# Reordering one attention step of a two-stage kernel on ScalarE and TensorE

## The chip, the cores and the metric

The kernel runs on one core of one Trainium2 chip. The metric is the device time of one execution in microseconds (us). The core has five engines that run their own instruction streams side by side: TensorE (PE, matrix products and transposes), VectorE (DVE), ScalarE (ACT), GpSimd (POOL) and SyncE (SP, which here only issues DMAs). They wait for one another through semaphores.

## The reference

The input `x` is (16, 512, 1024), the context the same. Two blocks follow one another. The first, the attention block, is a long convolution with a gate; the second is a mixture of experts.

```python
kv = einsum('bhil,bhjl->bijhl', k_, v_)            # k = v = context, head_dim 8, H = 64
y = irfft(rfft(kv, 2 * L) * rfft(ssm_kernel, 2 * L))[..., :L]   # causal convolution along L
out = einsum('bijhl,bhil->bjhl', y + kv * D, q_)   # q = layernorm(x)
x = x + tanh(g_xattn) * out
x = x + tanh(g_ffn) * experts(layernorm(x))        # 1 shared, 7 routed, top 2
```

The change is in the first block only.

## The kernel before, in words

`gated_conv` does the first block in 64 steps, one for each group `h` of eight rows; `experts` does the second. `steady` (L241) writes out the first four steps and the last two and puts the others in a loop of two steps a turn, the same on every engine. Each engine has its own function `step(h, u, ahead, back, back2)`, and the order of the calls in it is the order of the engine's work; it is written by hand. `h + 1` marks work for the next step, `h - 1` and `h - 2` work left from the steps before.

The convolution is a product of blocks of a Toeplitz matrix (`tz`, and `sz` for sums of blocks in the second half) with the products of keys, 36 pairs a head, in high and low parts (`kv_hi`, `kv_lo`), so that each block takes three matmuls of 288 columns (L690 to L692). A step of TensorE has eight parts `conv(h, u, 0)` to `conv(h, u, 7)` with 6, 12, 18, 24, 18, 30, 24 and 36 matmuls, and two parts `shared` with 12 each, which serve the second half. Even parts write the PSUM buffer `psY0`, odd ones `psY1`; part n waits until ScalarE has copied part n - 2 out (`conv_out`). Part 4 also waits for the `sz` filters and for `minus_v`, ScalarE's copy of the shared part with its sign turned. Part 0 and part 4 wait for `kv_lo`, which an adding DMA from GpSimd's queue completes (`add_low`), after ScalarE's `high` and `minus_high` have made `kv_hi` and minus `kv_hi`.

Between these parts stand blocks of four transposes of 128 x 128: `turn_x` (the normalized x, `xhat`, into `psQ`), `turn_o` (the gated result into `psO`), `turn_z` (the norm of the new x, `z`, into `psZ`), each in halves 0 and 1, and the small `gates` and `sum_gates`.

The chain around `z` runs over all engines. `turn_o(h-1, 1)` feeds VectorE's `residual(h-1, ..., 1)` (L621), which adds x, takes the statistics (L550) and aggregates them (L555); GpSimd's `roots(1, h-1)` makes mean and inverse deviation in three instructions of one column (L344, L345, L347); ScalarE's `normal_x1(h-1)` (L461) makes `z`, which SyncE stores (`store_z`), and which `turn_z(h-1, 0)` and, a step later, `turn_z(h-1, 1)` turn; ScalarE's `columns` (L470) copies them out. `roots(0, h)` is the same for `xhat`. VectorE's next work behind the statistics is `multiply(h, u, 0)` (L593 to L599), then `differences(h+1)` (L567). `pairs` (L638, L641) makes the key products and needs both parts of `kx`, made by `keys` (L384) and `keys_on` (L389).

SyncE's queue in a step: `load_sums(h)` (the `sz` filters, when the last step's eighth part is done), `load_filter(h+1)`, `load_keys(h+2)`, `store_zT(h-2)`, `store_x1(h-1)`, `load_x(h+1)`, `store_z(h-1)`.

Of the kernel before, what the change touches and what calls it, by code (L numbers as in the profile page):

```python
# [102 lines left out]
def gated_conv(nc, x, xT, cT, g_xattn, gate_w, expert_bias, filt_hi, filt_lo, z_d, zT_d, logit_d, out):  # L103
# [13 lines left out]
    H = S // HD  # L117
# [35 lines left out]
    with ExitStack() as ctx:  # L153
# [221 lines left out]
        def _(act):  # L375
# [88 lines left out]
            def columns(h, half):  # L464

                act.wait_ge(z_turned, 2 * h + half + 1)
                if half == 0:
                    wait(act, zT_out, 16 * h)
                    wait(act, parts_done, h)
                nc.scalar.activation(zT[:, half * G:(half + 1) * G, :].rearrange("p t n -> p (t n)"), psZ[:, :],  # L470
                                     ACT.Copy).then_inc(zT_set, 1)
# [19 lines left out]
            def step(h, u, ahead, back, back2):  # L491
                more = not (isinstance(h, int) and h >= H - 2)
                if ahead:
                    squares(h + 1, 0)
                conv_out(h, 0)
                if back2:
                    columns(h - 2, 0)
                conv_out(h, 1)
                if ahead:
                    high(h + 1, 1 - u, 0)  # L500
                if back2:
                    columns(h - 2, 1)
                conv_out(h, 2)
                if ahead:
                    minus_high(h + 1, 1 - u, 0)
                conv_out(h, 3)
                minus_v(h, 0, 0)
                minus_v(h, 0, 1)
                if back2:
                    gate_parts(h - 2)  # L510
                normal_x(h, u)
                if ahead:
                    squares(h + 1, 1)
                conv_out(h, 4)
                queries(h, u, 0)
                queries(h, u, 1)
                if more:
                    keys(h + 2)
                conv_out(h, 5)
                minus_v(h, 1, 0)  # L520
                minus_v(h, 1, 1)
                if more:
                    keys_on(h + 2)
                if ahead:
                    high(h + 1, 1 - u, 1)
                conv_out(h, 6)
                if ahead:
                    minus_high(h + 1, 1 - u, 1)
                if back:
                    normal_x1(h - 1)  # L530
                if ahead:
                    high_u(h + 1)
                conv_out(h, 7)

            steady(act, step)
            columns(H - 2, 0)
            columns(H - 2, 1)
            gate_parts(H - 2)
            normal_x1(H - 1)
# [146 lines left out]
        def _(pe):  # L686
# [88 lines left out]
            pe.wait_ge(const, 48)  # L775

            def step(h, u, ahead, back, back2):

                def turnings():
                    turn_x(h, 1)  # L780
                    if back:
                        turn_o(h - 1, 1)

                conv(h, u, 0)
                conv(h, u, 1)
                if back:
                    turn_o(h - 1, 0)
                if back2:
                    turn_z(h - 2, 1)
                conv(h, u, 2)  # L790
                conv(h, u, 3)
                if back2:
                    gates(h - 2)
                shared(h, u, 0)
                conv(h, u, 4)
                if back2:
                    sum_gates(h - 2)
                turn_x(h, 0)
                conv(h, u, 5, turnings)
                shared(h, u, 1)  # L800
                conv(h, u, 6)
                conv(h, u, 7)
                if back:
                    turn_z(h - 1, 0)

            steady(pe, step)
            turn_o(H - 1, 0)
# [967 lines left out]
```

## Time and profile before

| what | us |
|---|---|
| three runs | 4357.41, 4362.18, 4363.16 (median 4362.18) |
| the profiled execution's own time | 4357.41 |
| its span, first to last instruction | 4355.6 |
| PE busy | 4130.0 (95%) |
| PEld busy (weight loads beside PE) | 3766.7 (86%) |
| DVE busy | 2608.2 (60%) |
| ACT busy | 1898.5 (44%) |
| POOL busy | 997.7 (23%) |

The busy time is a sum over the whole span. The attention stage ends at about 2048 us, the experts fill the rest. Matmuls are pipelined, so one's duration is over twice the distance from its start to the next one's; for the work done, the distances count.

### The profile page before, as it was taken

The page shows a single profiled execution, that of the slowest core. Times are in us where ns is not written, and L with a number is a line of the kernel's source. Part 1 is how long each engine was busy: PE and PEld are TensorE (multiplying, and loading weights), DVE is VectorE, ACT ScalarE, POOL GpSimd, SP SyncE. Part 2 cuts the span into 40 slices and gives each one's busy share as a digit, 9 for nine tenths or more (in the row PEclk, how much of TensorE's full clock was granted, in tenths as well). Part 3 has the DMA queues.
Part 4 walks back from the last instruction along what each step waited for, and adds up shares of the span by engine and source line. Part 5 has one row for each costly group of instructions (what it writes and reads, how often), then busy time and mean ns, then how long its engine had stood idle before and what let it go on. Part 6 is the DMA issues. An engine that isn't in the chain of part 4 may idle for free.

```text
span 4355.6 us, 71272 instructions
## 1 busy us (share of the span) xinstructions
PE 4130.0 (95%) x25930; PEld 3766.7 (86%) x25930; DVE 2608.2 (60%) x2980; ACT 1898.5 (44%) x2451; POOL 997.7 (23%) x1200
## 2 busy tenths in 40 slices
PE   6999999999999999996899999999999999999997
PEld 6899999999999999996688888888888988988986
DVE  6899999999999999996434441222323332333331
ACT  6777777777777777774211111111112211121120
POOL 1232322232322332331000014451001211211111
PEclk9999999999999999998899999999999999999999
DMA  7878888878888888886532333423433443344332
GB/s 167 207 192 217 204 220 198 214 196 218 198 217 196 217 197 213 198 218 160 72 116 72 102 89 106 116 83 93 120 108 97 92 102 97 82 111 97 78 96 49
DMA packets 280375, 634.14 MB, mean 146 GB/s; under 512 B 45840, under 2 KB 111866, under 8 KB 280246
## 3 DMA queue, kind: packets, MB, share of 16 engines
q1 hardware_dynamic: 218582, 413.89, 31.6%
q0 software_dynamic: 61664, 218.41, 26.7%
q8 instruction: 95, 1.56, 0.1%
q14 instruction: 34, 0.28, 0.0%
HBM read 311.03 MB, written 170.16 MB: 110 GB/s over the span
## 4 chain that ended last, share of the span: by engine, by line
PE 48%; DMA 2%; DVE 1%; issue 1%; ACT 0%; SPq 0%; POOL 0%; DVEq 0%; POOLq 0%; ACTq 0%
PE moe_ps L1644 11%; PE moe_ps L1645 11%; PE moe_ps L1646 11%; PE moe_ps L1662 5%; PE moe_ps L1663 5%; PE moe_ps L1664 5%; PE moe_psT L1633 1%; DMA out<-moe_y,moe_add_i 1%; DVE moe_zl L1542 1%; DMA moe_y<-out 0%; ACT moe_zh L1314 0%; DMA out<-moe_y 0%; DVE moe_hid L1555 0%; DVE moe_y L1569 0%; DMA moe_zin<-zT_d 0%
## 5 line engine op out<-in xcount | busy, mean ns | idle before, releaser
L1644 PE MATMUL moe_ps<-moe_zh,moe_w1h 128*128 128x512 f32 (+2 forms) x2368 | 861.7, 364 | 36.9 <-DVE moe_zl L1542 22.9
L1645 PE MATMUL moe_ps<-moe_zl,moe_w1h 128*128 128x512 f32 (+2 forms) x2368 | 859.3, 363 | 0.0
L1646 PE MATMUL moe_ps<-moe_zh,moe_w1l 128*128 128x512 f32 (+2 forms) x2368 | 857.4, 362 | 0.0
L690 PE MATMUL att_psY<-att_kv_hi,att_tz_hi 128*128 128x288 f32 x2560 | 767.3, 300 | 40.2 <-DMA att_kv_lo<-att_kv 39.9
L692 PE MATMUL att_psY<-att_kv_hi,att_tz_lo 128*128 128x288 f32 x2560 | 756.0, 295 | 0.0
L691 PE MATMUL att_psY<-att_kv_lo,att_tz_hi 128*128 128x288 f32 x2560 | 755.6, 295 | 0.0
L1555 DVE TENSOR_TENSOR moe_hid<-moe_ps,moe_act_s 128x512 f32<-128x512 f32 (+2 forms) x148 | 91.6, 619 | 893.5 <-PE moe_ps L1646 869.5
L1644 PEld LDWEIGHTS moe_ps<-moe_zh,moe_w1h 128*128 128x128 f32 x2368 | 446.6, 189 | 89.8 <-issue 38.3
L690 PEld LDWEIGHTS att_psY<-att_kv_hi,att_tz_hi 128*128 128x128 f32 x2560 | 482.6, 189 | 41.2 <-issue 40.5
L1646 PEld LDWEIGHTS moe_ps<-moe_zh,moe_w1l 128*128 128x128 f32 x2368 | 447.9, 189 | 51.5
L1645 PEld LDWEIGHTS moe_ps<-moe_zl,moe_w1h 128*128 128x128 f32 x2368 | 447.2, 189 | 51.1 <-issue 0.2
L691 PEld LDWEIGHTS att_psY<-att_kv_lo,att_tz_hi 128*128 128x128 f32 x2560 | 482.7, 189 | 0.0
L692 PEld LDWEIGHTS att_psY<-att_kv_hi,att_tz_lo 128*128 128x128 f32 x2560 | 482.1, 188 | 0.0
L1662 PE MATMUL moe_ps<-moe_w2h,moe_hh 128*117 128x512 f32 (+1 forms) x1072 | 428.2, 399 | 10.8 <-DVE moe_y L1569 7.9
L429 ACT ACTIVATE att_y<-att_psY 128x576 f32<-128x576 f32 x512 | 332.7, 650 | 225.9 <-PE att_psY L692 219.8
L1663 PE MATMUL moe_ps<-moe_w2l,moe_hh 128*117 128x512 f32 (+1 forms) x1072 | 420.1, 392 | 0.0
L1664 PE MATMUL moe_ps<-moe_w2h,moe_hl 128*117 128x512 f32 (+1 forms) x1072 | 420.0, 392 | 0.0
L690 PE MATMUL att_psY<-att_kv_hi,att_sz_hi 128*128 128x288 f32 x1024 | 323.1, 316 | 98.0 <-DMA att_sz_lo<-filt_lo 92.4
L1326 ACT ACTIVATE moe_act_s<-moe_ps 128x512 f32<-128x512 f32 (+2 forms) x148 | 79.9, 540 | 766.9 <-PE moe_ps L1646 766.9
L1331 ACT ACTIVATE moe_hh<-moe_hid 128x512 fp32r<-128x512 f32 (+2 forms) x148 | 85.1, 575 | 712.1 <-DVE moe_hid L1555 712.1
L344 POOL TENSOR_TENSOR att_root<-att_mv,att_eps 128x1 f32<-128x1 f32 x128 | 154.2, 1205 | 1044.1 <-DVE att_mv L555 1028.8
L692 PE MATMUL att_psY<-att_kv_hi,att_sz_lo 128*128 128x288 f32 x1024 | 303.4, 296 | 0.0
(188 smaller groups left out, 7911.6 us busy)
## 6 DMA issues: line engine op xcount, KB each, us to landing
att_kv_lo<-att_kv POOLq DMA_DIRECT2D x128, 1152.0 KB, 13.4
att_kT<-in_cT SPq DMA_DIRECT2D x64, 512.0 KB, 12.8
att_xn<-in_x SPq DMA_DIRECT2D x64, 512.0 KB, 5.8
out<-att_x SPq DMA_DIRECT2D x64, 512.0 KB, 4.8
z_d<-att_z SPq DMA_DIRECT2D x64, 512.0 KB, 8.4
zT_d<-att_zT SPq DMA_DIRECT2D x64, 512.0 KB, 15.1
moe_zin<-zT_d SPq DMA_DIRECT2D x64, 512.0 KB, 5.0
moe_y<-out SPq DMA_DIRECT2D x128, 256.0 KB, 4.0
```

The costliest lines, as they stand in the source:

```text
L344: link(nc.gpsimd.tensor_tensor(root[k][:, 0:1], mv[k][:, 1:2], eps[:, :], ALU.add), 1)
L429: nc.scalar.activation(y[a // G][:, a % G].rearrange("p (c b) i -> p c (b i)", c=2), psY[n % 2][:, :, 0:NB * PAIRS], ACT.Copy).then_inc(y_ ...
L690: nc.tensor.matmul(acc, w_hi[:, cols], x_hi, start=start, stop=False, skip_group_check=True)
L691: nc.tensor.matmul(acc, w_hi[:, cols], x_lo, start=False, stop=False, skip_group_check=True)
L692: return nc.tensor.matmul(acc, w_lo[:, cols], x_hi, start=False, stop=stop, skip_group_check=True)
L1555: nc.vector.tensor_tensor(hid[:, 0:w], ps1[j % 2][:, 0, 0:w], act_s[:, 0:w], ALU.mult).then_inc(gated, 1)
L1644: nc.tensor.matmul(acc, w1h[:, c, cols], zh[:, c, 0:w], start=(c == 0), stop=False)
L1645: nc.tensor.matmul(acc, w1h[:, c, cols], zl[:, c, 0:w], start=False, stop=False)
L1646: last = nc.tensor.matmul(acc, w1l[:, c, cols], zh[:, c, 0:w], start=False, stop=(c == C - 1))
L1662: nc.tensor.matmul(acc, hh[grp.u][:, f, rows], w2h[:, f, cols], start=(f == 0), stop=False)
L1663: nc.tensor.matmul(acc, hh[grp.u][:, f, rows], w2l[:, f, cols], start=False, stop=False)
L1664: last = nc.tensor.matmul(acc, hl[grp.u][:, f, rows], w2h[:, f, cols], start=False, stop=(f == FC - 1))
```

## The change

ScalarE's and TensorE's `step` are written in another order. On ScalarE, in the order of a step: `high(h+1, ..., 0)` goes ahead of conv_out 1; `columns(h, 0)` leaves the start of the step two later for the end of the step one later; `normal_x` goes ahead of conv_out 3 and `queries(h, u, 0)` behind the first pair of `minus_v`; `high(h+1, ..., 1)` goes ahead of conv_out 5; `normal_x1(h-1)` goes ahead of `minus_high(h+1, ..., 1)`, and so of conv_out 6 (it stood behind both); `keys` and `keys_on` go to both sides of conv_out 7. On TensorE `turn_x(h, 0)` goes ahead of conv 4, `turn_x(h, 1)` ahead of conv 5 (from between its halves), and `turn_z(h-1, 0)` ahead of conv 7. VectorE, GpSimd and SyncE keep their order.

```diff
@@ -493,47 +493,46 @@
                 if ahead:
                     squares(h + 1, 0)
                 conv_out(h, 0)
-                if back2:
-                    columns(h - 2, 0)
-                conv_out(h, 1)
                 if ahead:
                     high(h + 1, 1 - u, 0)
+                conv_out(h, 1)
                 if back2:
                     columns(h - 2, 1)
                 conv_out(h, 2)
                 if ahead:
                     minus_high(h + 1, 1 - u, 0)
+                normal_x(h, u)
                 conv_out(h, 3)
                 minus_v(h, 0, 0)
                 minus_v(h, 0, 1)
+                queries(h, u, 0)
                 if back2:
                     gate_parts(h - 2)
-                normal_x(h, u)
                 if ahead:
                     squares(h + 1, 1)
                 conv_out(h, 4)
-                queries(h, u, 0)
                 queries(h, u, 1)
-                if more:
-                    keys(h + 2)
+                if ahead:
+                    high(h + 1, 1 - u, 1)
                 conv_out(h, 5)
                 minus_v(h, 1, 0)
                 minus_v(h, 1, 1)
-                if more:
-                    keys_on(h + 2)
-                if ahead:
-                    high(h + 1, 1 - u, 1)
-                conv_out(h, 6)
-                if ahead:
-                    minus_high(h + 1, 1 - u, 1)
                 if back:
                     normal_x1(h - 1)
                 if ahead:
+                    minus_high(h + 1, 1 - u, 1)
+                conv_out(h, 6)
+                if ahead:
                     high_u(h + 1)
+                if back:
+                    columns(h - 1, 0)
+                if more:
+                    keys(h + 2)
                 conv_out(h, 7)
+                if more:
+                    keys_on(h + 2)
 
             steady(act, step)
-            columns(H - 2, 0)
             columns(H - 2, 1)
@@ -775,12 +774,6 @@
             def step(h, u, ahead, back, back2):
-
-                def turnings():
-                    turn_x(h, 1)
-                    if back:
-                        turn_o(h - 1, 1)
-
...
@@ -792,16 +785,17 @@
                 shared(h, u, 0)
+                turn_x(h, 0)
                 conv(h, u, 4)
                 if back2:
                     sum_gates(h - 2)
-                turn_x(h, 0)
-                conv(h, u, 5, turnings)
+                turn_x(h, 1)
+                conv(h, u, 5, (lambda: turn_o(h - 1, 1)) if back else None)
                 shared(h, u, 1)
                 conv(h, u, 6)
-                conv(h, u, 7)
                 if back:
                     turn_z(h - 1, 0)
+                conv(h, u, 7)
```

The end of a step on ScalarE, before (step 3, the last that is written out; L384 is `keys`, L429 `conv_out`, L437 `minus_v`, L389 `keys_on`, L406 `high`, L412 `minus_high`, L461 `normal_x1`, L420 `high_u`):

```order
L384 ACTIVATE att_kx<-att_kT 128x128x8
L429 ACTIVATE att_y<-att_psY 128x576
L437 ACTIVATE att_psY<-att_psY 128x288 x2
L389 ACTIVATE att_kx<-att_kT 128x128x3
L406 ACTIVATE att_kv_hi<-att_kv 128x2304
L429 ACTIVATE att_y<-att_psY 128x576
L412 ACTIVATE att_kv_lo<-att_kv_hi 128x2304
L461 ACTIVATE att_z<-att_x,att_root 128x1024
L420 ACTIVATE att_u_hi<-att_diff 128x1152
L429 ACTIVATE att_y<-att_psY 128x576
```

And now, the same stretch of the changed kernel (L470 is `columns`):

```order
L406 ACTIVATE att_kv_hi<-att_kv 128x2304
L429 ACTIVATE att_y<-att_psY 128x576
L437 ACTIVATE att_psY<-att_psY 128x288 x2
L461 ACTIVATE att_z<-att_x,att_root 128x1024
L412 ACTIVATE att_kv_lo<-att_kv_hi 128x2304
L429 ACTIVATE att_y<-att_psY 128x576
L420 ACTIVATE att_u_hi<-att_diff 128x1152
L470 ACTIVATE att_zT<-att_psZ 128x512
L384 ACTIVATE att_kx<-att_kT 128x128x8
L429 ACTIVATE att_y<-att_psY 128x576
L389 ACTIVATE att_kx<-att_kT 128x128x3
```

The instruction that makes `z` has moved ahead of `minus_high` and of conv_out 6, and the turned `z` is copied out within the same step.

On TensorE, the end of conv 7, `turn_z` and the start of the next step's conv 0, before:

```order
L690 MATMUL att_psY<-att_kv_hi,att_tz_hi 128x288
L691 MATMUL att_psY<-att_kv_lo,att_tz_hi 128x288
L692 MATMUL att_psY<-att_kv_hi,att_tz_lo 128x288
L756 MATMUL att_psZ<-att_ident,att_z 128x128 x4
L690 MATMUL att_psY<-att_kv_hi,att_tz_hi 128x288
L691 MATMUL att_psY<-att_kv_lo,att_tz_hi 128x288
L692 MATMUL att_psY<-att_kv_hi,att_tz_lo 128x288
```

Now `turn_z` (L755 of the changed kernel) stands between the end of conv 6 and the start of conv 7, which begins with a block of `sz`:

```order
L689 MATMUL att_psY<-att_kv_hi,att_tz_hi 128x288
L690 MATMUL att_psY<-att_kv_lo,att_tz_hi 128x288
L691 MATMUL att_psY<-att_kv_hi,att_tz_lo 128x288
L755 MATMUL att_psZ<-att_ident,att_z 128x128 x4
L689 MATMUL att_psY<-att_kv_hi,att_sz_hi 128x288
L690 MATMUL att_psY<-att_kv_lo,att_sz_hi 128x288
L691 MATMUL att_psY<-att_kv_hi,att_sz_lo 128x288
```

The four transposes of `z` are 36 matmuls earlier in the order.

## Rows read from the trace of the kernel before

**Rows 1.** Busy time by stretch: PE, PEld, DVE, ACT, POOL; granted clock, DMA share, GB/s.
```profile
800.00:1100.00 300.00, 285.87 (x2261) 279.64 (x2260) 278.43 (x280) 227.80 (x291) 90.78 (x76) 0.99 0.82 205
```

**Rows 2.** Who waited for whom, PE, 100 to 2000: us in total, times, longest.
```profile
PE att_psY L690 <- DMA att_sz_lo<-filt_lo: 91.0, 58, 3.0
...
PE att_psZ L756 <- ACT att_z L461: 0.4, 2, 0.3
```

**Rows 3.** Timeline, PE, step 31: start us, duration us, engine, line, operation [idle before].
```profile
1001.99 0.60 PE L756 MATMUL att_psZ<-att_ident,att_z 128*128 128x128 f32 x4
1002.34 0.38 PE L690 MATMUL att_psY<-att_kv_hi,att_tz_hi 128*128 128x288 f32 x1
...
1013.49 0.29 PE L692 MATMUL att_psY<-att_u_hi,att_tz_lo 128*128 128x288 f32 x1
1015.33 0.39 PE L690 MATMUL att_psY<-att_kv_hi,att_sz_hi 128*128 128x288 f32 x1 [1.55 <-DMA att_sz_lo<-filt_lo]
...
1021.19 0.38 PE L690 MATMUL att_psY<-att_kv_hi,att_sz_hi 128*128 128x288 f32 x1
...
1028.15 0.29 PE L690 MATMUL att_psY<-att_kv_hi,att_sz_hi 128*128 128x288 f32 x1
...
1032.92 0.60 PE L756 MATMUL att_psZ<-att_ident,att_z 128*128 128x128 f32 x4
```

**Rows 4.** DMA, 1033 to 1046 (share in 40 slices, issues) and 1001 to 1033.
```profile
DMA  0999787999979699978899999998998897899989
DMA packets 820, 2.70 MB, mean 207 GB/s; under 512 B 70, under 2 KB 70, under 8 KB 820
att_sz_lo<-filt_lo SPq DMA_DIRECT2D x1, 320.0 KB, 12.5
...
z_d<-att_z SPq DMA_DIRECT2D x2, 512.0 KB, 8.4
```

**Rows 5.** Timeline, DVE, step 31: pairs, residual, first product, differences.
```profile
1004.14 1.75 DVE L638 TENSOR_TENSOR att_kv<-att_kx 128x1536 f32<-128x1536 f32 x1
...
1021.47 0.75 DVE L621 SCALAR_TENSOR_TENSOR att_x<-att_psO,att_tg,att_xn 128x512 f32<-128x512 f32 x1 [1.08 <-PE att_psO L748]
...
1023.40 2.29 DVE L593 TENSOR_TENSOR att_prod<-att_y,att_qx 128x2048 f32<-128x2048 f32 x1
...
1028.10 1.35 DVE L567 TENSOR_TENSOR att_diff<-att_kv 128x1152 f32<-128x1152 f32 x1
```

**Rows 6.** Timeline, POOL: step 22 (one row), then step 31.
```profile
743.11 0.18 POOL L344 TENSOR_TENSOR att_root<-att_mv,att_eps 128x1 f32<-128x1 f32 x1 [10.42 <-DVE att_mv L555]
...
1007.88 0.19 POOL L344 TENSOR_TENSOR att_root<-att_mv,att_eps 128x1 f32<-128x1 f32 x1 [5.96 <-DVE att_mv L555]
...
1008.91 0.27 POOL L347 TENSOR_SCALAR att_root<-att_mv,att_root 128x1 f32<-128x1 f32 x1 [0.21 <-POOL att_root L345]
...
1023.40 2.34 POOL L344 TENSOR_TENSOR att_root<-att_mv,att_eps 128x1 f32<-128x1 f32 x1 [10.16 <-DVE att_mv L555]
...
1028.00 1.51 POOL L347 TENSOR_SCALAR att_root<-att_mv,att_root 128x1 f32<-128x1 f32 x1 [0.21 <-POOL att_root L345]
```

**Rows 7.** Timeline, ACT, step 31 and the end of step 30.
```profile
1001.11 1.16 ACT L420 ACTIVATE att_u_hi<-att_diff 128x1152 fp32r<-128x1152 f32 x1
1002.18 0.65 ACT L429 ACTIVATE att_y<-att_psY 128x576 f32<-128x576 f32 x1
...
1003.96 0.59 ACT L470 ACTIVATE att_zT<-att_psZ 128x512 f32<-128x512 f32 x1
...
1006.26 2.13 ACT L406 ACTIVATE att_kv_hi<-att_kv 128x2304 fp32r<-128x2304 f32 x1 [0.60 <-DVE att_kv L641]
...
1022.67 1.14 ACT L384 ACTIVATE att_kx<-att_kT 128x1024 f32<-128x1024 f32 x1 [0.75 <-DMA att_kT<-in_cT]
...
1025.37 0.62 ACT L389 ACTIVATE att_kx<-att_kT 128x384 f32<-128x384 f32 x1
...
1030.91 1.24 ACT L461 ACTIVATE att_z<-att_x,att_root 128x1024 f32<-128x1024 f32 x1
```

## The prediction

> All times are microseconds. Step 31 of the 64 attention steps stands for the others; the clock of the working below is that of its rows.
>
> **What bounds the kernel now.** I first read the busy shares by stretch: in the attention stage TensorE is busy 286 of 300 us, at a granted clock of 0.99, which is the upper of its two levels [rows 1]. So the stage goes at TensorE's pace plus its waits, and only what makes TensorE wait, or stop waiting, can move the time. Then the table of who waited for whom: in the stage TensorE's own waits are 91.0 us for the second-half filter `sz_lo`, 58 times, and next to nothing for `z` (0.4 us, twice) [rows 2]. Then the timeline of one step, to place these waits. The end of conv 7 of the step before is the start of `turn_z`, 1001.99, and conv 7 of this step ends at 1032.92: a period of 30.93. From 1001.99 the work runs without a break to the last matmul of `shared(h, 0)`, 1013.49 plus the 0.13 from one start to the next in a full row of matmuls (conv 7 is 36 of them in 4.77, from 1028.15 to 1032.92), so 1013.62: 11.63 of work. Conv 4 starts at 1015.33, which is 1.71 later (1.55 counted idle, for `sz_lo`) [rows 3]. From there it is 17.59 of work to the end of conv 7.
>
> The filters `sz` are asked for when conv 7 of the last step ends, and take 12.5 from issue to landing; the DMA engines are nine tenths busy in that stretch, with the adding DMA and the 512 KB store of `z` (8.4 to land) in it too [rows 4]. So conv 4 starts 13.34 after conv 7's end (1015.33 - 1001.99) whatever TensorE does in between, down to its 11.63 of work.
>
> **The change on TensorE.** No matmul is added or removed. `turn_x(h, 0)` goes from behind conv 4 to ahead of it and `turn_z(h-1, 0)` from behind conv 7 to ahead of it. A turn of four transposes costs 0.35 (1001.99 to 1002.34) [rows 3]. So the work between conv 7's end and conv 4 stays 11.63 (less one turn, plus one), and conv 4 to conv 7's end stays 17.59. `turn_x(h, 1)` moves from between the halves of conv 5 to ahead of it, which costs nothing either way. These moves are worth 0 in themselves; what counts is what each turn now waits for.
>
> **The new wait: turn_z ahead of conv 7.** It needs `z`, and `z` hangs on this chain. `turn_o(h-1, 1)` inside conv 5 ends at 1021.19; VectorE's residual starts at 1021.47, having waited 1.08 for just that; statistics follow; POOL's three small instructions run one after the other from 1023.40, the third from 1028.00 to 1029.51 [rows 3, 5, 6]. From turn_o's end to the roots that is 8.32. ScalarE's `normal_x1` then takes 1.24 [rows 7], plus an estimated 0.1 to hand over: `z` is there 9.66 after turn_o's end. TensorE's work from turn_o's end to the start of conv 7 is 1028.15 - 1021.19 = 6.96. So TensorE now waits 9.66 - 6.96 = 2.70 in every step, plus 0.1 to start. Before, `turn_z` came 4.77 (conv 7) later, and that covered it: `z` was set at 1030.91 + 1.24 = 1032.15, `turn_z` went at 1032.92 [rows 3, 7].
>
> Why POOL is slow here, and whether it will stay so, decides the case. The same three instructions for the other norm run from 1007.88 to 1009.18, 1.30 in all; here each ends when a VectorE product ends: the first at 1025.74 beside the product of 1023.40 + 2.29 = 1025.69, the third at 1029.51 beside the difference of 1028.10 + 1.35 = 1029.45 [rows 5, 6]. VectorE's own order is unchanged: `multiply(h, 0)` still follows the statistics at once, and its inputs (the fourth conv result and the queries) are ready some 7 us earlier. So the 6.1 on POOL stays. The Trainium skill, SBUF — State Buffer, "Who interferes with whom", states that a VectorE instruction with two SBUF inputs blocks a GpSimd instruction that reads SBUF for its whole length. The rows agree: POOL's ends follow VectorE's; by that rule the wait is the 2.70 above. Were the slowness POOL's own chance of the moment, 1.30 in place of 6.1 would leave no wait; that is the first rival below.
>
> **What else is moved on ScalarE.** (a) `normal_x1` now stands ahead of `minus_high`, conv_out 6, `high_u`, a `columns`, `keys` and conv_out 7. ScalarE reaches it early and waits for the roots, with all these queued behind. After `z` they take, up to conv_out 7, 2.13 (`minus_high`, of the size of `high`) + 0.65 + 1.16 + 0.59 + 1.14, less an estimated 0.1 of overlap each, about 5.2 [rows 7]; TensorE meanwhile does turn_z and conv 7, 0.35 + 4.77 = 5.1. So conv_out 7 is about 0.1 late: it is hidden, and only because TensorE is late too. (b) `keys_on` is now behind conv_out 7, and VectorE's `pairs(h+1, 0)` needs it: conv_out 7 ends 0.84 after conv 7's end (1002.18 + 0.65), `keys_on` 0.6 later, `pairs` takes 2.1 (1004.14 until the `high` that waited for it starts, 1006.26), so it ends at about 3.5. ScalarE's `high` (2.13) then stands ahead of conv_out 1 in place of behind it: 3.55 to 5.7, conv_out 1 until 6.3. Conv 3 wants that bank after convs 0 to 2, 36 matmuls or 4.8, and two turns, 0.7, with 0.2 for the changes between them: 5.7 [rows 3, 5, 7]. That is a new wait of about 0.55 at conv 3, but it lies in the 1.71 that TensorE waits for the filters anyway; uncovered it would cost 0.55. (c) `normal_x` (of `normal_x1`'s size, 1.24) ahead of conv_out 3: from 6.3 on, 0.59 + 0.65 + 2.13 + 1.24 + 0.65 less overlaps puts the end of conv_out 3 near 11.0; the first `minus_v` behind it is a small copy, and conv 4 wants it at 12.2: hidden. (d) `keys(h+2)` late in the step no longer waits for its load; that wait was ScalarE's, off the path: 0. (e) `high(h+1, 1)` before conv_out 5: it needs `pairs(h+1, 1)`, with which VectorE was through by 1021.47 - 1.08 = 1020.39, 18.4 from the start of the count, and now some 0.7 earlier; so it ends near 19.8. Conv 5's second half ends at 12.4 + 5.5 + 2.0 = 19.9 (15 matmuls): 0, with little to spare [rows 5].
>
> **The DMA stretch.** The store of `z` now leaves some 5 us before conv 7's end (it was 0.8), and the adding DMA's `minus_high` ends about 3.2 before it, where it was 1.9. So the filters meet less traffic. Bounds for the start of conv 4 after conv 7's end: 11.63 + 0.55 = 12.2 if they land in time, 13.34 if nothing gets better. I take 12.4, near the lower bound, since the 512 KB of `z` at the 207 GB/s of that stretch are about 2.5 us of its capacity [rows 4].
>
> **Sum.** New period: 12.4 (to conv 4) + 5.51 (conv 4 to turn_o's end: 1021.19 - 1015.33, less the 0.35 of turn_x) + 9.66 (to `z`) + 0.1 + 0.35 (turn_z) + 4.77 (conv 7) = 32.79. Against 30.93 that is +1.86 a step. 63 steps have a `normal_x1`, so +117. On the profiled execution's own 4357.4 this gives 4474.6. The runs shown have their median at 4362.2, 4.8 above that execution, so a median may lie at either; I say 4475. The expert stage has no edit: 0.
>
> **Rivals.**
> 1. POOL's roots are quick in the new order (1.3, not 6.1). Then `z` is there 4.9 after turn_o's end, before TensorE needs it, and the period is 12.2 to 13.34 plus 17.59, so 29.8 to 30.93: 4286 to 4357. For it: the 1.30 of the other norm. Against it: the unchanged VectorE order. It decides from the point where POOL's three take under 3.4 (6.1 less 2.7). Chance 0.07.
> 2. POOL's first instruction gets in ahead of VectorE's product. It did so at 743.11, where it took 0.18 in place of 2.34 [rows 6]. By the product's end the second is then free too, so one product less is waited out; I take 1.6 as saved, leaving a wait of 1.2 and a period of 31.2, so +16, or +4 with filters that land at once: 4361 to 4374. The same section of the Trainium skill says that whichever instruction starts first holds the port pair; by that rule a small shift of the start could do this in many steps. Chance 0.06, as both start at the same times relative to each other as before.
> 3. The filters don't come earlier, because the adding DMA and the `zT` store crowd them. Period 13.34 + 5.51 + 9.66 + 5.22 = 33.73, +2.8 a step: 4534. For it: they were always the last to land. Against it: less traffic. Chance 0.12.
>
> My forecast has the remaining 0.75. Slower by over 0.2% (the least that a measurement of this kernel can tell from no change): the forecast and rival 3, 0.87, with a little of rival 2, 0.88. Faster: 0.06, most of rival 1. Same: 0.06, the rest of both. The range of the forecast: a wait for `z` 0.9 shorter gives 60, the unimproved filters give 177; so 4417 to 4535. That leaves rivals 1 and 2 outside, about 0.13.
>
> **What would show it.** In the profile of the changed kernel the table of waits should have TensorE waiting at `psZ` for `att_z` about 63 times for some 2.8 each, 170 to 180 in all; the wait for `sz_lo` smaller than 91; ScalarE waiting 3 to 4 at `att_z` for POOL's third instruction; POOL's first instruction of the second norm still 2.3 long; and an attention stage longer by about 117. The forecast is wrong if POOL's second norm takes 1.3, or if `psZ` shows no wait.

## The result and the profile after

The changed kernel takes 4534.5 us (median of 4 runs, 4532.8 to 4537.8), the kernel before, run beside it, 4362.7: a ratio of 1.0392, 95% interval 1.0372 to 1.0411. The profiled execution has a span of 4537.6 us, 182 more than before. The attention stage ends at 2234 us in place of 2048, so all of the loss lies there.

Who waited for whom in the stage, as in [rows 2], here from 100 to 2150 (us in total, times, longest):

```profile
ACT att_z L461 <- POOL att_root L347: 245.4, 60, 6.1
...
PE att_psZ L755 <- ACT att_z L461: 158.7, 60, 4.6
...
PE att_psY L689 <- ACT att_y L429: 17.0, 60, 0.3
```

TensorE's wait for `z`, 0.4 us before, is 158.7. The 91.0 for the `sz` filters of [rows 2] are gone altogether: `sz_lo` now lands 7.2 us after its issue (median of 18), where it took 12.5 [rows 4].

```profile
att_sz_lo<-filt_lo SPq DMA_DIRECT2D x18, 320.0 KB, 7.2
```

The timeline of TensorE over one step, to be laid beside [rows 3] (992.29 and 1026.59 are two starts of conv 0):

```profile
992.29 0.29 PE L689 MATMUL att_psY<-att_kv_hi,att_tz_hi 128*128 128x288 f32 x1
...
995.68 0.38 PE L689 MATMUL att_psY<-att_kv_hi,att_tz_hi 128*128 128x288 f32 x1
...
1001.97 0.64 PE L764 MATMUL att_psL<-att_zT,att_gate_s 128*32 128x128 f32 x16
...
1004.60 0.38 PE L689 MATMUL att_psY<-att_kv_hi,att_sz_hi 128*128 128x288 f32 x1
...
1010.01 0.38 PE L689 MATMUL att_psY<-att_kv_hi,att_sz_hi 128*128 128x288 f32 x1
...
1019.77 0.84 PE L755 MATMUL att_psZ<-att_ident,att_z 128*128 128x128 f32 x4 [2.75 <-ACT att_z L461]
1020.26 0.59 PE L689 MATMUL att_psY<-att_kv_hi,att_sz_hi 128*128 128x288 f32 x1
1020.65 0.44 PE L690 MATMUL att_psY<-att_kv_lo,att_sz_hi 128*128 128x288 f32 x1
1020.89 0.44 PE L691 MATMUL att_psY<-att_kv_hi,att_sz_lo 128*128 128x288 f32 x1
...
1026.59 0.29 PE L689 MATMUL att_psY<-att_kv_hi,att_tz_hi 128*128 128x288 f32 x1
```

TensorE idles 2.75 us ahead of `turn_z`. Behind it the matmuls start 0.24 us apart (1020.65, 1020.89), where they start 0.13 apart elsewhere. The busy time and granted clock by stretch, with the columns of [rows 1]: the step up to the end of its wait for `z`, the last 6.8 us of it (`turn_z` and conv 7), and 300 us of the stage.

```profile
992.30:1019.70 27.40, 24.43 (x196) 23.42 (x194) 25.00 (x26) 18.16 (x26) 8.03 (x7) 1.00 0.81 198
1019.70:1026.50 6.80, 6.73 (x40) 6.73 (x41) 4.03 (x4) 5.14 (x6) 1.23 (x1) 0.75 0.66 143
...
800.00:1100.00 300.00, 272.91 (x2037) 264.45 (x2036) 253.19 (x254) 202.71 (x261) 81.27 (x68) 0.95 0.77 183
```

The granted clock is 1.00 up to the end of the wait, which is 2.4 GHz. In the 6.8 us behind it the mean is 0.75: about half of that stretch is at the lower level, 1.2 GHz. A mean of 0.75 over 6.80 us is 1.70 us of work lost. The Trainium skill, TensorE: Matmul & The Clock Gate, "Part 1: The HAM clock gate", states that an idle array is clocked at half rate and a busy one at full rate. The rows agree: in the stage, up to its last steps, each stretch at the lower level lies beside a wait of TensorE of 2.4 us or more.

The chain that makes `z`, to be laid beside [rows 5 to 7]: VectorE, then GpSimd, then ScalarE.

```profile
1010.29 0.75 DVE L620 SCALAR_TENSOR_TENSOR att_x<-att_psO,att_tg,att_xn 128x512 f32<-128x512 f32 x1
...
1012.23 2.29 DVE L592 TENSOR_TENSOR att_prod<-att_y,att_qx 128x2048 f32<-128x2048 f32 x1
1014.43 1.75 DVE L594 TENSOR_TENSOR att_prod<-att_y,att_qx 128x1536 f32<-128x1536 f32 x1
...
1016.92 1.33 DVE L566 TENSOR_TENSOR att_diff<-att_kv 128x1152 f32<-128x1152 f32 x1
```
```profile
1012.23 2.34 POOL L344 TENSOR_TENSOR att_root<-att_mv,att_eps 128x1 f32<-128x1 f32 x1 [8.81 <-DVE att_mv L554]
1014.65 1.97 POOL L345 TENSOR_TENSOR att_root<-att_root,att_minus_half 128x1 f32<-128x1 f32 x1
1016.83 1.48 POOL L347 TENSOR_SCALAR att_root<-att_mv,att_root 128x1 f32<-128x1 f32 x1 [0.21 <-POOL att_root L345]
```
```profile
1018.47 1.24 ACT L461 ACTIVATE att_z<-att_x,att_root 128x1024 f32<-128x1024 f32 x1 [4.19 <-POOL att_root L347]
```

It is the chain of before, unchanged in length: turn_o ends at 1010.01, the roots at 1018.31, 8.30 later (8.32 before).

The prediction's sum, term by term, on this step (the measured column is differences of the starts above):

| term | forecast | measured |
|---|---|---|
| conv 7's end to conv 4 | 12.4 | 12.31 |
| conv 4 to turn_o's end | 5.51 | 5.41 |
| turn_o's end to turn_z's start | 9.76 | 9.76 |
| turn_z | 0.35 | 0.49 |
| conv 7 | 4.77 | 6.33 |
| sum | 32.79 | 34.30 |

The wait came out as forecast, and the work ahead of it to 0.2 us (0.09 and 0.10 less). What the forecast lacks is 0.14 on turn_z and 1.56 on conv 7, together the 1.70 that the granted clock took.

This step is a typical long one: 34.30 is 3.37 more than the 30.93 of step 31 before, which times 63 would be 212. The mean from step to step, between one block of `gates` and the next and without the first and last few, is 34.0 where it was 31.0, since some steps are shorter, as follows. The stage is 186 us longer, and the kernel 172 between the medians.

The trace holds a small experiment of its own. In 5 of 63 steps GpSimd's first instruction got in ahead of VectorE's product, as in the prediction's second rival. One of them:

```profile
739.87 0.18 POOL L344 TENSOR_TENSOR att_root<-att_mv,att_eps 128x1 f32<-128x1 f32 x1 [8.82 <-DVE att_mv L554]
740.13 2.49 POOL L345 TENSOR_TENSOR att_root<-att_root,att_minus_half 128x1 f32<-128x1 f32 x1
```
```profile
745.79 0.66 PE L755 MATMUL att_psZ<-att_ident,att_z 128*128 128x128 f32 x4 [1.13 <-ACT att_z L461]
```
```profile
743.60:752.00 8.40, 7.27 (x56) 6.85 (x54) 7.72 (x8) 7.09 (x8) 1.97 (x2) 1.00 0.54 130
```

The wait is 1.13 us, the clock stays at 1.00, and the step is 31.0 us long where the one ahead of it is 34.1. Part of this is given back: in three of the five cases, this one among them, the lower clock behind the next wait lasts twice as long (6.8 us), and that step is 35.5.

### The profile page after: what moved, and what is told of

It is laid out like the page before. It is cut to its first block, busy times and chain, and to the rows that moved or that the text cites. A ratio compares the mean times of both kernels' runs of the same rounds, so it can differ in the third digit from the quotient of the medians.

```text
span 4537.6 us, 71272 instructions
## 1 busy us (share of the span) xinstructions
PE 4231.6 (93%) x25930; PEld 3847.9 (85%) x25930; DVE 2616.4 (58%) x2980; ACT 1887.7 (42%) x2451; POOL 978.4 (22%) x1200
## 3 DMA queue, kind: packets, MB, share of 16 engines
q8 instruction: 95, 1.56, 0.1%
## 4 chain that ended last, share of the span: by engine, by line
PE 46%; DMA 2%; DVE 1%; issue 1%; ACT 0%; SPq 0%; POOL 0%; DVEq 0%; POOLq 0%; ACTq 0%
PE moe_ps L1638 10%; PE moe_ps L1639 10%; PE moe_ps L1640 10%; PE moe_ps L1656 4%; PE moe_ps L1658 4%; PE moe_ps L1657 4%; PE moe_psT L1627 1%; DMA out<-moe_y,moe_add_i 1%; DMA out<-moe_y 1%; DVE moe_zl L1536 0%; DMA moe_y<-out 0%; ACT moe_zh L1308 0%; DVE moe_hid L1549 0%; DVE moe_y L1563 0%; DMA moe_zin<-zT_d 0%
## 5 line engine op out<-in xcount | busy, mean ns | idle before, releaser
L689 PE MATMUL att_psY<-att_kv_hi,att_tz_hi 128*128 128x288 f32 x2560 | 793.5, 310 | 58.1 <-DMA att_kv_lo<-att_kv 40.3
L690 PE MATMUL att_psY<-att_kv_lo,att_tz_hi 128*128 128x288 f32 x2560 | 773.3, 302 | 0.0
L691 PE MATMUL att_psY<-att_kv_hi,att_tz_lo 128*128 128x288 f32 x2560 | 770.1, 301 | 0.0
L689 PEld LDWEIGHTS att_psY<-att_kv_hi,att_tz_hi 128*128 128x128 f32 x2560 | 503.2, 197 | 84.0 <-ACT att_y L429 43.7
L690 PEld LDWEIGHTS att_psY<-att_kv_lo,att_tz_hi 128*128 128x128 f32 x2560 | 501.0, 196 | 0.0
L691 PEld LDWEIGHTS att_psY<-att_kv_hi,att_tz_lo 128*128 128x128 f32 x2560 | 498.9, 195 | 0.0
L429 ACT ACTIVATE att_y<-att_psY 128x576 f32<-128x576 f32 x512 | 329.8, 644 | 195.2 <-PE att_psY L691 195.0
L637 DVE TENSOR_TENSOR att_kv<-att_kx 128x1536 f32<-128x1536 f32 x128 | 224.7, 1755 | 214.2 <-ACT att_kx L389 205.9
L689 PE MATMUL att_psY<-att_kv_hi,att_sz_hi 128*128 128x288 f32 x1024 | 340.7, 333 | 0.1
```

The lines of the kernel that those rows point to most:

```text
L429: nc.scalar.activation(y[a // G][:, a % G].rearrange("p (c b) i -> p c (b i)", c=2), psY[n % 2][:, :, 0:NB * PAIRS], ACT.Copy).then_inc(y_ ...
L637: nc.vector.tensor_tensor(dst[:, :, HD:RUN].rearrange("p m (d i) -> p m d i", i=HD), runs(kx, tiles, 0, [0, D1], [1, HD]), runs(kx, tiles, ...
L689: nc.tensor.matmul(acc, w_hi[:, cols], x_hi, start=start, stop=False, skip_group_check=True)
L690: nc.tensor.matmul(acc, w_hi[:, cols], x_lo, start=False, stop=False, skip_group_check=True)
L691: return nc.tensor.matmul(acc, w_lo[:, cols], x_hi, start=False, stop=stop, skip_group_check=True)
```

## The experiments

Each ratio is to the kernel before, run beside it on the same chip.

**1. Roots without VectorE in their way (`yield_after`).**

```diff
                 if back:
                     residual(h - 1, 1 - u, 1)
+                    dve.wait_ge(rooted[1], ROOT * (h - 1) + ROOT)
                 multiply(h, u, 0)
```

> The changed kernel, with one wait added: VectorE waits for GpSimd's three root instructions of the second norm before it starts multiply(h, 0). Theory A (the roots take 6.1 us only because VectorE's products of two SBUF tiles hold GpSimd up, and the rest of the loss is the granted clock that falls behind TensorE's wait for z): the three roots take 1.3 us, z is there about 5 us after turn_o, TensorE does not wait at turn_z (6.96 us of work lie between), the clock stays at its upper level, and the step falls from 34.3 to 29.8 us, or to what VectorE allows, 30 to 31 us with 1.4 us more of waiting in it: 4275 to 4360 us in all. Theory B (the roots are slow of themselves at this place): VectorE waits 6 us a step, becomes the bound with some 35 us a step: 4580 us or more.

Measured: 4388.1 us, ratio 1.0015 (0.9978 to 1.0053). GpSimd's three instructions, and the waits of the stage:

```profile
1019.46 0.19 POOL L344 TENSOR_TENSOR att_root<-att_mv,att_eps 128x1 f32<-128x1 f32 x1 [9.69 <-DVE att_mv L554]
1019.73 0.56 POOL L345 TENSOR_TENSOR att_root<-att_root,att_minus_half 128x1 f32<-128x1 f32 x1
1020.50 0.26 POOL L347 TENSOR_SCALAR att_root<-att_mv,att_root 128x1 f32<-128x1 f32 x1 [0.21 <-POOL att_root L345]
```
```profile
PE att_psY L690 <- ACT att_y L429: 117.3, 120, 1.8
...
DVE att_prod L592 <- POOL att_root L347: 105.3, 62, 1.8
```

Theory A's mechanism holds, and B falls: with VectorE standing still the three take 1.30 us in place of 6.08, and TensorE's wait for `z` is gone from the steps. One wait, which costs VectorE 1.7 us a step, brings the ratio from 1.0392 down to 1.0015, nine tenths of the loss and more. The time missed A's range by 28 us: the step is 31.5 us, not 30 to 31, and new waits of TensorE for conv_out stand where the wait for `z` was. Experiment 7 asks what holds it there.

**2. turn_z back behind conv 7, ScalarE's order left (`turnz_back`).**

```diff
                 conv(h, u, 6)
+                conv(h, u, 7)
                 if back:
                     turn_z(h - 1, 0)
-                conv(h, u, 7)
```

and on ScalarE `columns(h - 1, 0)` behind `keys_on(h + 2)`.

> The changed kernel with turn_z(h-1, 0) behind conv 7 again on TensorE, and columns(h-1, 0) behind keys_on on ScalarE; normal_x1 stays ahead of minus_high and conv_out 6. Theory A (moving normal_x1 ahead of the conv copies costs by itself, and was hidden only behind TensorE's own wait): ScalarE still waits some 4 us for the roots with conv_out 6 and 7 behind it; conv_out 7 ends about 32.7 us after the last conv 7's end, where conv 1 wants it at 31.0: TensorE waits 1.5 to 2 us a step at conv 0 or 1 for ScalarE's copies, the step is about 31.5 us, 4390 us in all, with the clock at its upper level. Theory B (only the place of turn_z costs): 29.8 us a step, 4285 us.

Measured: 4519.6 us, ratio 1.0316 (1.0274 to 1.0357). The steps are 31 to 36 us, 33.5 in the mean. All waits of TensorE in one step:

```profile
1005.87 0.40 PE L689 MATMUL att_psY<-att_kv_hi,att_tz_hi 128*128 128x288 f32 x1 [1.52 <-ACT att_y L429]
...
1011.27 0.40 PE L689 MATMUL att_psY<-att_kv_hi,att_tz_hi 128*128 128x288 f32 x1 [0.28 <-ACT att_y L429]
...
1019.09 0.39 PE L689 MATMUL att_psY<-att_kv_hi,att_sz_hi 128*128 128x288 f32 x1 [1.56 <-DMA att_kv_lo<-att_kv]
```

Theory B falls by 235 us: turn_z's place isn't all. A is right in kind, the wait for conv_out is 1.52 as forecast, but it left out a second thing behind `normal_x1`: `minus_high`, and with it the adding DMA, which now lands 1.56 us late for conv 4. In the changed kernel both lay under TensorE's wait for `z`. A also expected the clock at its upper level, and that missed: 23 of 96 waits over 1 us have a stretch at the lower level behind them. A step is 33.5 us where it is 30.1 in experiment 6, so ScalarE's order costs some 3.4 us a step with turn_z in its old place. That is the price of the early `normal_x1` with the copies queued behind it and of the new places of `high`, `keys` and `keys_on` together; no run has `normal_x1` alone. In the changed kernel this cost and that of turn_z overlap nearly whole.

**3. The wait filled with work (`fill`).**

```diff
+            def fill(h, u):
+                wait(pe, zT_set, 2 * h)
+                for k in range(20):
+                    nc.tensor.matmul(psZ[:, 0:NB * PAIRS], tz_hi[u][:, 0:P], half_of(kv_hi[u], NT - 1, 0),
+                                     start=True, stop=True, skip_group_check=True)
...
                 if back:
+                    fill(h - 1, u)
                     turn_z(h - 1, 0)
                 conv(h, u, 7)
```

> The changed kernel, with 20 matmuls of 288 columns (2.65 us) put on TensorE ahead of turn_z(h-1, 0), written to the buffer that turn_z then overwrites: the wait for z is filled with work that counts for nothing. Theory A (the clock falls because TensorE idles for z): the clock stays at its upper level, conv 7 takes 4.8 us again in place of 6.3, the wait for z shrinks to 0.1 to 0.3 us, the step is 32.6 to 32.8 us, about 4440 us in all, 95 us less than the changed kernel. Theory B (the clock falls for another reason, as the load of the whole core): conv 7 stays at 6.3 us and the time at 4535 us or above.

Measured: 4466.0 us, ratio 1.0195 (1.0157 to 1.0232). The filling and turn_z behind it in one step, and the stage's row:

```profile
1009.53 2.79 PE L753 MATMUL att_psZ<-att_kv_hi,att_tz_hi 128*128 128x288 f32 x20
1012.45 0.66 PE L761 MATMUL att_psZ<-att_ident,att_z 128*128 128x128 f32 x4
```
```profile
200.00:1900.00 1700.00, 1679.56 (x13197) 1628.12 (x13197) 1509.07 (x1507) 1214.49 (x1558) 477.33 (x416) 1.00 0.80 196
```

The clock is 1.00 in the whole stretch, the step 32.4 to 32.8, against the 32.79 that the prediction had without the clock. TensorE does 20 useless matmuls a step more, and the kernel is faster than the changed one by 68 us between the medians, or by 86 between the two ratios (1.97% of 4363; the runs of the kernel before differ by a few tenths of a per cent from one set to the next, and a ratio takes most of that out). Theory A holds; the 95 that it forecast lies within what the two intervals leave open (86, give or take 18). That splits the loss of 172: about half is the clock, the other half the wait less what the filters gave back.

**4. turn_z ahead of conv 7 as the only edit (`before_turnz`).**

```diff
                 conv(h, u, 6)
-                conv(h, u, 7)
                 if back:
                     turn_z(h - 1, 0)
+                conv(h, u, 7)
```

> The kernel before with one edit alone: turn_z(h-1, 0) ahead of conv 7. Theory A (turn_z ahead of conv 7 costs what z is late by, plus the clock): here ScalarE makes z behind minus_high, 3.9 us after conv 7 wants to start, so TensorE waits about 4 us a step and the clock then falls for part of conv 7 (1.6 us): 5 to 5.5 us a step, 4680 to 4710 us in all; moving normal_x1 ahead of minus_high was thus what the changed kernel did right for this place. Theory B (the loss came from ScalarE's order and not from turn_z): near 4360 us.

Measured: 4643.8 us, ratio 1.0593 (1.0551 to 1.0635). turn_z in one step:

```profile
1014.62 1.11 PE L756 MATMUL att_psZ<-att_ident,att_z 128*128 128x128 f32 x4 [3.88 <-ACT att_z L461]
```

Theory A holds in kind: a wait of 3.88 for a forecast 3.9, a stage clock of 0.93. The total is 36 us under its range; the waits for the filters, which the forecast left standing, are gone from this trace too. This one edit costs 5.9%; the changed kernel, which has it beside its other moves, loses only 3.9%. Here ScalarE's queue sets the time of `z`: its instructions from `keys_on` up to `normal_x1` stand almost back to back (0.27 us idle among them in one step). The expectation puts the gain of the changed kernel down to `normal_x1` ahead of `minus_high`, and experiment 5 contradicts it.

**5. ScalarE's copies first, turn_z left ahead of conv 7 (`copies_first`).**

```diff
-                if back:
-                    normal_x1(h - 1)
                 if ahead:
                     minus_high(h + 1, 1 - u, 1)
                 conv_out(h, 6)
+                if back:
+                    normal_x1(h - 1)
```

> The changed kernel with one edit on ScalarE: minus_high and conv_out 6 ahead of normal_x1 again, so that ScalarE does them while it would wait for GpSimd's roots; TensorE keeps turn_z ahead of conv 7. Theory A (the time of z is set by turn_o, VectorE and GpSimd's roots, 9.76 us after turn_o, and ScalarE's queue only waits along): z comes at the same moment, TensorE waits at turn_z as before, the clock still falls, and the time stays within 15 us of the changed kernel's 4535. Theory B (the loss is ScalarE's, by what is queued behind normal_x1): some 100 us faster, near 4440.

Measured: 4551.5 us, ratio 1.0419 (1.0391 to 1.0448). The wait is the same as in the changed kernel to 1%:

```profile
PE att_psZ L755 <- ACT att_z L461: 160.3, 59, 4.8
```

B falls. Theory A holds but for 2 us (17 from the changed kernel's 4535 where it allowed 15; the intervals of the two ratios overlap). With `minus_high` and conv_out 6 ahead of it, `normal_x1` still waits for the roots (0.77 us at 1024.12), so the roots decide, and this move gains nothing. So it isn't `normal_x1` ahead of `minus_high` that keeps `z` from being as late as in experiment 4. What is left are ScalarE's other moves, `high` ahead of conv_out 5 and `keys` at the end of the step; no run tests these alone. A small loss is seen in the 7 steps in which GpSimd gets in first: TensorE waits 1.87 us there, where it waited 1.13 in the changed kernel, and the clock falls behind each.

**6. Both costly moves taken back (`combined`).** `keys` and `keys_on` go to new places, to both sides of conv_out 6; the other moves are kept. On ScalarE `high` behind conv_out 1 and `columns(h - 2, 0)` behind conv_out 0 as before, turn_z behind conv 7, and at the end of the step:

```diff
-                if back:
-                    normal_x1(h - 1)
                 if ahead:
                     minus_high(h + 1, 1 - u, 1)
+                if more:
+                    keys(h + 2)
                 conv_out(h, 6)
+                if more:
+                    keys_on(h + 2)
+                if back:
+                    normal_x1(h - 1)
                 if ahead:
                     high_u(h + 1)
-                if back:
-                    columns(h - 1, 0)
-                if more:
-                    keys(h + 2)
                 conv_out(h, 7)
-                if more:
-                    keys_on(h + 2)
```

> The changed kernel with its two costly moves taken back: turn_z behind conv 7 with columns at the start of the next steps, high behind conv_out 1, and on ScalarE minus_high, keys, conv_out 6 and keys_on ahead of normal_x1, in the time in which the changed kernel waits for the roots. The early normal_x, queries, turn_x and the early second high stay. Theory A (only what stands between turn_o, the roots and TensorE's next use of z, and what is queued behind it, costs): no wait of TensorE for z or for ScalarE's copies, the wait for the sz filters smaller than the 1.5 us of the kernel before, a step of 30.0 to 30.7 us, 4300 to 4345 us. Theory B (the step is held at 31 us by the DMA queue, whatever the order): 4355 to 4375 us, with the wait for the filters as in the kernel before.

Measured: 4273.8 us, ratio 0.9790 (0.9765 to 0.9815): 2.1% faster than the kernel before (1.9 to 2.4), 5.8% faster than the changed one. Its waits, and the stage's row:

```profile
PE att_psY L690 <- DMA att_sz_lo<-filt_lo: 17.5, 13, 1.8
PE att_psY L690 <- ACT att_psY L437: 12.7, 37, 0.5
...
PE att_psZ L756 <- ACT att_z L461: 7.9, 11, 4.7
```
```profile
200.00:1900.00 1700.00, 1667.36 (x13234) 1626.03 (x13232) 1632.87 (x1641) 1327.25 (x1697) 542.81 (x452) 1.00 0.86 214
```

Most steps are 29.5 to 29.8 us, the mean is 30.1. The time is 26 us better than theory A's range, B falls: the wait for the filters is 17.5 us in all where it was 91.0. The adding DMA and the store of `z` are both issued earlier here, 3.4 and 2.6 us ahead of `sz_lo` where it was 2.1 and 1.5 (medians); which of them helps was not told apart. VectorE is busy 1633 of 1700 us, 96%, and is near to being the bound together with TensorE.

**7. Experiment 1 without the row behind conv_out 7 (`yield_early`).** The wait of VectorE as there; conv_out 1 ahead of `high`, and `keys_on` ahead of conv_out 7.

> The changed kernel with VectorE's wait for the roots (as in yield_after), and conv_out 1 ahead of high, and keys_on ahead of conv_out 7. In yield_after the step was 31.5 us, with 120 waits of TensorE for conv_out, in all 117 us, since keys_on, pairs, high and conv_out 1 stand in a row behind conv_out 7. Theory A (that row was what held it): these waits go, the step falls to 30.0 to 30.8 us, 4300 to 4350 us. Theory B (VectorE, with 29 us of work and 1.4 to 1.8 us of waiting in a step, is the bound): the step stays at 31 to 31.6 us, 4360 to 4390 us, with VectorE's idle time but for this wait near nothing.

Measured: 4358.5 us, ratio 0.9979 (0.9952 to 1.0006). The waits of TensorE are smaller, others have come:

```profile
PE att_psY L689 <- ACT att_psY L437: 46.0, 61, 0.9
PE att_psY L689 <- ACT att_y L429: 41.7, 60, 0.7
```

All of VectorE's idle times in one step of it:

```profile
1008.33 0.21 DVE L553 BATCH_NORM_AGGREGATE att_mv<-att_stats 128x2 f32<-128x12 f32 x1 [0.15 <-DVE att_stats L548]
...
1022.63 0.21 DVE L553 BATCH_NORM_AGGREGATE att_mv<-att_stats 128x2 f32<-128x12 f32 x1 [0.15 <-DVE att_stats L548]
...
1024.55 2.29 DVE L591 TENSOR_TENSOR att_prod<-att_y,att_qx 128x2048 f32<-128x2048 f32 x1 [1.71 <-POOL att_root L347]
```

The step is 31.0 to 31.4 us, and but for the wait put in VectorE stands still for 0.3: theory B's mark, with a time 1.5 us below its range. A's 4300 to 4350 is missed. 31.25 less 1.71 is 29.5, just the step of experiment 6. So VectorE is the bound of this run, and it is VectorE that pays for the roots' free run; in experiment 6 `z` comes as late as ever, where TensorE asks for it later, and that costs next to nothing.

**8. The first half of the change alone (`front_only`).** The kernel before with `normal_x` ahead of conv_out 3, `queries(h, 0)` behind the first `minus_v` pair, and

```diff
                 shared(h, u, 0)
+                turn_x(h, 0)
                 conv(h, u, 4)
...
-                turn_x(h, 0)
-                conv(h, u, 5, turnings)
+                turn_x(h, 1)
+                conv(h, u, 5, (lambda: turn_o(h - 1, 1)) if back else None)
```

with `keys(h + 2)` moved next to `keys_on(h + 2)`.

> The kernel before with the first half of the change alone: normal_x ahead of conv_out 3, queries(h, 0) behind the first minus_v pair, turn_x(h, 0) ahead of conv 4 and turn_x(h, 1) ahead of conv 5 (keys goes behind the second minus_v pair). Everything about z and columns stays. Theory A (turn_x, 0.35 us, now lies in TensorE's wait for the filters, which ends 13.3 us after conv 7's end in any case): 0.35 us less a step, 4335 to 4345 us. Theory B (nothing is gained, as the filters land later or ScalarE's copies come late): 4355 to 4370 us.

Measured: 4353.9 us, ratio 0.9966 (0.9943 to 0.9989). TensorE waits 79.5 us for the filters where it waited 91.0:

```profile
PE att_psY L689 <- DMA att_sz_lo<-filt_lo: 79.5, 59, 2.2
```

A gain of about 15 us, with an interval from 5 to 25, so theory A's 22 is not excluded, though its range of times is missed by 9 us; B's is missed by 1. `turn_x` does go into the wait: TensorE's idle time ahead of conv 4 is 1.38 where it was 1.57 (medians), and not 0.35 less, as `sz_lo` lands 0.1 later (12.46 us after its issue, 12.37 before).

**9. turn_z ahead of conv 7 in the good order (`combined_turnz`),** the edit of experiment 4 on `combined`.

> The kernel called combined, with one edit: turn_z(h-1, 0) ahead of conv 7. In combined the roots end some 8 us after turn_o and z 1.3 us later, so that z is there 2.7 us after conv 7 wants to start. Theory A (this place of turn_z costs 2.7 us of waiting and, behind it, 1.5 us of conv 7 at the lower clock, whatever ScalarE's order): the step goes from 29.9 us to about 34.1 us, 4510 to 4545 us in all, with TensorE waiting for z some 60 times, 155 to 175 us in all, and a mean granted clock of 0.97. Theory B (in a good order of ScalarE the place costs only its wait, or less): 4440 us or less.

Measured: 4494.5 us, ratio 1.0307 (1.0289 to 1.0324), which by the ratios is some 225 us more than `combined`, 5.3%.

```profile
PE att_psZ L756 <- ACT att_z L461: 169.2, 61, 4.7
```

Theory A holds in kind, 16 us under its range: 161 us (169.2 less 7.9) are the wait. The rest, some 64, is the clock, whose mean over the run is 0.971 where `combined` has 0.991 (by estimate 90 us, 0.029 of 4500 less 0.009 of 4283), less the 30 us of `combined`'s waits for the filters and for `minus_v`, which are gone here. The steps are 33.8 us, but about each fifth is 32.2: there the wait is as long and the clock stays up. The place of turn_z by itself thus costs more than the whole loss of the change.

**10. turn_z in the middle of conv 7 (`combined_mid`),** between its two halves, on `combined`.

> The kernel called combined, with turn_z(h-1, 0) between the two halves of conv 7, 2.4 us of work later than in the changed kernel and 2.4 us earlier than in combined. Theory A (what counts is by how much z comes after TensorE asks for it, and only a long wait brings the clock down): TensorE waits 0.3 to 0.5 us a step there, the clock stays at its upper level, and the time is 4285 to 4310 us. Theory B (any wait for z, however short, costs the clock as well): 1.5 us more a step, 4370 us or above.

Measured: 4286.2 us, ratio 0.9833 (0.9816 to 0.9849), 0.4% more than `combined`.

```profile
PE att_psZ L756 <- ACT att_z L461: 36.3, 57, 4.7
```
```profile
200.00:1900.00 1700.00, 1671.14 (x13249) 1627.34 (x13248) 1633.93 (x1642) 1324.45 (x1700) 530.58 (x453) 1.00 0.87 214
```

Theory A holds: short waits, 0.6 us in the mean where it had 0.3 to 0.5, cost no more than themselves, and the clock stays up. The exceptions bear it out: in the 4 steps in which TensorE waits 2.4 to 2.7 us, the clock falls. Between asking for `z` at the start of conv 7 and in its middle, 2.4 us apart, lie 208 us.

## What of the prediction held, and the term that was short

- **The mechanism, and its place.** As forecast. TensorE waits for `z` at turn_z ahead of conv 7, 60 times, 158.7 us (forecast 170 to 180 over 63 steps). Experiments 4 and 9 show that this place alone is enough for more than the whole loss, and 10 that half of conv 7 later it costs next to nothing. It is not the only costly move: experiment 2, with turn_z back, still loses 3.2%.
- **Why GpSimd's roots take 6 us there.** As argued, and now shown by experiment 1 rather than read from coinciding ends: 6.08 beside VectorE's products, 1.30 without. The first rival fell with it.
- **The second rival** came true in 5 of 63 steps, at the length forecast for it (31.0 for 31.2). The kernel before had 2 such steps; what decides which of the two gets in first stays open.
- **The filters.** The 12.4 taken for 12.2 to 13.34 measured 12.31. The third rival fell; the wait for the filters is gone.
- **The wait at conv 3** was forecast at 0.55, under the wait for the filters. It shows as 0.28 of idle time a step (17.0 us in all). From the start of conv 2 to the `gates` behind conv 3 the distance is 6.29 us (995.68 to 1001.97), and in step 31 before it was 5.74 (1005.60 to 1011.34), so the cost is 0.55, as forecast. Since the filters are in time, nothing hides it: it stands in the 12.31.

```profile
1005.60 0.38 PE L690 MATMUL att_psY<-att_kv_hi,att_tz_hi 128*128 128x288 f32 x1
...
1011.34 0.64 PE L765 MATMUL att_psL<-att_zT,att_gate_s 128*32 128x128 f32 x16
```

- **(a) on ScalarE,** "hidden, and only because TensorE is late too": experiment 2 bears it out in kind; the 3.4 us a step found there are the price of ScalarE's whole new order. The step named conv_out 7 and left out the adding DMA behind `minus_high`. In the changed kernel conv_out 7 isn't late at all: ScalarE idles 1.95 us ahead of it for TensorE, whose conv 7 is longer than forecast.
- **The failed step is the term of conv 7.** The sum took 4.77 from the trace of before, at the upper clock, for a conv 7 that now follows an idle TensorE; it measured 6.33, and turn_z 0.49 for 0.35. Experiment 3 keeps the clock up by filling the wait, and gives the step as forecast, 32.4 to 32.8. The prediction took the clock of its rows for the whole working and gave no reason why it should stay there behind the wait that it forecast. So the 117 us forecast became 172. The measured time, 4534.5, lies at the very upper end of the range (4535), and that end was put there for a cause, late filters, that did not occur: the third rival's figure was 4534, and its mechanism was not there. That the range holds the measured time is luck.

## What to carry to other kernels

Before an instruction is moved to an earlier place in an in-order engine, add up the chain that feeds it from its last fixed event, and compare it with the work that the engine has from that same event to the new place: here 9.66 us against 6.96, three additions decide it. A wait on TensorE of some microseconds is then to be priced with the work behind it at the lower clock. One that can't be avoided can be filled, and if another place is free the instruction that waits is better moved. A gain can lie on the engine that waited along: ScalarE's idle 4 us ahead of the roots took in four other instructions, in a version 2.1% faster than the kernel before.

## What the runs showed of the hardware

- Three GpSimd instructions on one column each (0.19, 0.56 and 0.27 us alone) take 2.34, 1.97 and 1.48 us while VectorE runs products of two SBUF tiles back to back. The first and the third end with a VectorE instruction (14.57 and 14.52, 18.31 and 18.25 in the step above), the second 0.44 behind one (16.62 and 16.18). Released together, GpSimd got in first in 5 of 63 steps. The Trainium skill, SBUF — State Buffer, "Who interferes with whom", calls the shared port pair an exclusive lock and says that the order of issue decides who blocks. The rows agree, with 0.18 for the instruction that was first and 2.49 for the next.
- What a wait of TensorE does to the clock was not all or nothing. Counted over the stage: in the changed kernel 54 of 54 waits over 2.5 us had a stretch at the lower level behind them; in `combined_turnz`, with waits of the same length, 43 of 54; in the kernel before, with 58 waits over 1 us and all but one under 2.5, 5 of 58. One of the 5, behind a wait of 1.99, which made that step 32.8 us long in place of 31:

```profile
950.00:954.00 4.00, 2.01 (x15) 1.78 (x14) 3.93 (x5) 2.62 (x5) 1.05 (x1) 0.99 1.00 277
954.00:957.30 3.30, 3.30 (x17) 3.30 (x16) 3.27 (x4) 0.00 (x0) 0.00 (x0) 0.50 1.08 318
```

  The length of the wait is not all: of 61 waits of about 1.7 us in `yield_after` 4 were followed by a fall, of 8 waits of 1.87 in `copies_first` all 8. So a wait is to be priced with a chance that the clock falls, taken from rows with waits like it; what else decides was not tested.
- Twenty matmuls that compute nothing, put into each such wait, made the changed kernel faster by 1.5 to 2% (68 us between the medians, 86 by the ratios).
